# Forward DFT on sums and differences of rows n and 98 - n, in two row tiles of 50 and 49 rows

## The edit

The input of the transposes is no longer `xn` itself but a folded copy of it, `folded`, in the space of `kT`, with 113 columns per r: 0 to 49 hold the sums (0 and 49 unpaired), 64 to 112 the differences (64 unpaired), those between are zero. VectorE forms the sums in four instructions of 128x384, GpSimd the differences likewise, ScalarE copies the unpaired ones. A transpose then gives 113 rows. Each of eight groups has two DFT matmuls, of rows 0 to 49 and 64 to 112; both bring all 99 frequencies (cosine for even and sine for odd f from the first, the reverse from the second), and each group waits for both evictions of the one before. The next image's norm steps 0 to 6 follow groups 1 to 7, and steps 7 and 8 follow the loop. The spectrum is stored in rows of 4 KB instead of 8 KB, and the constant that reads it has its odd frequencies swapped.

```diff
+FOLD = 64 + NA // 2
...
+    fold = np.zeros((FOLD, NFA), np.float32)
+    fold[0:50, 0::2], fold[0:50, 1::2] = np.cos(ang)[0:50, 0::2], -np.sin(ang)[0:50, 1::2]
+    fold[64:FOLD, 1::2], fold[64:FOLD, 0::2] = np.cos(ang)[0:49, 1::2], -np.sin(ang)[0:49, 0::2]
...
-        NGROUP, LAG = 16, 4
+        NGROUP, LAG = 8, 1
...
                     if not final:
                         load_image(b + 1)
                     for s in range(4):
-                        c, half = s // 2, s % 2
                         sp.wait_ge(u_evac0, 8 * b + 2 * s + 2 + FREE)
                         sp.wait_ge(u_evac1, 8 * b + 2 * s + 2 + FREE)
-                        sp.dma_start(spec_d[:, bass.ds(b, 1), c, half * 2048:(half + 1) * 2048].rearrange("f a n -> f (a n)"),
-                                     ustage[:, s % 2].rearrange("p a n -> p (a n)")).then_inc(u_stored[s % 2], 16)
+                        sp.dma_start(spec_d[:, bass.ds(b, 1), :, s * 1024:(s + 1) * 1024].rearrange("f a c n -> f (a c) n"),
+                                     ustage[:, s % 2].rearrange("p (c a) n -> p c (a n)", c=2)).then_inc(u_stored[s % 2], 16)
 
                 for b in range(NIMG - 1):
                     whole_image(b, False)
...
                             copy_values(b, w - 2)
                     for k in range(NW - 2, NW):
                         add_positional(b, k)
+                    pool.wait_ge(normed, 14 * b + 14 + FREE)
+                    alone(pool)
+                    for g in range(4):
+                        rows = slice(8 * g, 8 * g + 8)
+                        nc.gpsimd.tensor_tensor(folded[:, rows, 65:FOLD].rearrange("p r n -> p n r"), strided[:, 1:49, rows],
+                                                strided[:, 97:49:-1, rows], ALU.subtract).then_inc(fold_diff, 1)
 
                 with pool.Fori(0, NIMG) as b:
                     whole_image(b)
...
                             project(b, k + 1)
                         norm_step(b, 1, k)
 
-                    pe.wait_ge(normed, 14 * b + 14 + FREE)
+                    pe.wait_ge(fold_ends, 2 * b + 4)
                     for t in range(8):
+                        if t % 2 == 0:
+                            pe.wait_ge(fold_sum, 4 * b + t // 2 + 1)
+                            pe.wait_ge(fold_diff, 4 * b + t // 2 + 1)
                         if t >= 4:
                             if t % 2 == 0:
                                 pe.wait_ge(ut_evac0, 4 * b + t // 2 - 1)
                             else:
                                 pe.wait_ge(ut_evac1, 4 * b + t // 2 - 1)
                         for r in range(4):
-                            t0 = 4 * t + r
-                            src = xn[:, t0:t0 + RF * (NA - 1) + 1:RF]
-                            last = nc.tensor.transpose(ps[0:NA, 4 + t % 4, r * C:(r + 1) * C], src, ident[:])
+                            last = nc.tensor.transpose(ps[0:FOLD, 4 + t % 4, r * C:(r + 1) * C], folded[:, 4 * t + r, :], ident[:])
                         last.then_inc(tr_ready, 1)
                     pe.wait_ge(ut_evac0, 4 * b + 4)
                     pe.wait_ge(ut_evac1, 4 * b + 4)
-                    for q in range(NGROUP):
-                        c, grp = q // 8, q % 8
-                        if q >= 2:
-                            if q % 2 == 0:
-                                pe.wait_ge(u_evac0, 8 * b + q // 2 + FREE)
-                            else:
-                                pe.wait_ge(u_evac1, 8 * b + q // 2 + FREE)
-                        nc.tensor.matmul(ps[0:NFA, q % 2, :], dft[:, c, :], utok[:, 4 * grp:4 * grp + 4, :],
-                                         start=True, stop=True).then_inc(dft_ready, 1)
-                        if not final and LAG <= q < LAG + NW + 2:
-                            if q == LAG:
+                    for grp in range(NGROUP):
+                        if grp:
+                            pe.wait_ge(u_evac0, 8 * b + grp + FREE)
+                            pe.wait_ge(u_evac1, 8 * b + grp + FREE)
+                        for z, rows in enumerate((slice(0, 50), slice(64, FOLD))):
+                            nc.tensor.matmul(ps[0:NFA, z, :], dft[rows, :], utok[rows, 4 * grp:4 * grp + 4, :],
+                                             start=True, stop=True).then_inc(dft_ready, 1)
+                        if not final and grp >= LAG:
+                            if grp == LAG:
                                 pe.wait_ge(x_loaded, 16 * b + 32)
-                            norm_step(b + 1, 0, q - LAG)
+                            norm_step(b + 1, 0, grp - LAG)
+                    if not final:
+                        for k in range(NGROUP - LAG, NW + 2):
+                            norm_step(b + 1, 0, k)
 
                 pe.wait_ge(x_loaded, 16)
                 for k in range(NW + 2):
...
                             exps(b, k)
                     for k in range(NW + 1):
                         norm_step(b, 1, k)
+                    act.wait_ge(normed, 14 * b + 14 + FREE)
+                    nc.scalar.activation(folded[:, :, 0:50:49], strided[:, 0:50:49, :].rearrange("p n r -> p r n"), ACT.Copy).then_inc(fold_ends, 1)
+                    nc.scalar.activation(folded[:, :, 64], strided[:, 0, :], ACT.Copy).then_inc(fold_ends, 1)
                     for t in range(1, 8, 2):
                         act.wait_ge(tr_ready, 8 * b + t + 1)
-                        nc.scalar.activation(utok[:, 4 * t:4 * t + 4, :].rearrange("p a b -> p (a b)"), ps[0:NA, 4 + t % 4, :], ACT.Copy).then_inc(ut_evac1, 1)
-                    for q in range(NGROUP):
-                        if q % 2 == 1:
-                            s = q // 4
-                            act.wait_ge(dft_ready, NGROUP * b + q + 1)
-                            act.wait_ge(u_stored[s % 2], u_free(s, b))
-                            nc.scalar.activation(ustage[:, s % 2, q % 4, :], ps[0:NFA, q % 2, :], ACT.Copy).then_inc(u_evac1, 1)
-                        if not final and LAG <= q <= LAG + NW:
-                            norm_step(b + 1, 0, q - LAG)
+                        nc.scalar.activation(utok[:, 4 * t:4 * t + 4, :].rearrange("p a b -> p (a b)"), ps[0:FOLD, 4 + t % 4, :], ACT.Copy).then_inc(ut_evac1, 1)
+                    for grp in range(NGROUP):
+                        s = grp // 2
+                        act.wait_ge(dft_ready, 16 * b + 2 * grp + 2)
+                        act.wait_ge(u_stored[s % 2], u_free(s, b))
+                        nc.scalar.activation(ustage[:, s % 2, 2 + grp % 2, :], ps[0:NFA, 1, :], ACT.Copy).then_inc(u_evac1, 1)
+                        if not final and grp >= LAG:
+                            norm_step(b + 1, 0, grp - LAG)
+                    if not final:
+                        norm_step(b + 1, 0, NW)
 
                 for k in range(NW + 1):
                     norm_step(0, 0, k)
...
                         if k + 1 < NW:
                             residual(b, k + 1)
                         norm_step(b, 1, k)
+                    dve.wait_ge(normed, 14 * b + 14 + FREE)
+                    for g in range(4):
+                        rows = slice(8 * g, 8 * g + 8)
+                        nc.vector.tensor_tensor(folded[:, rows, 1:49].rearrange("p r n -> p n r"), strided[:, 1:49, rows],
+                                                strided[:, 97:49:-1, rows], ALU.add).then_inc(fold_sum, 1)
                     for t in range(0, 8, 2):
                         dve.wait_ge(tr_ready, 8 * b + t + 1)
-                        nc.vector.tensor_copy(utok[:, 4 * t:4 * t + 4, :].rearrange("p a b -> p (a b)"), ps[0:NA, 4 + t % 4, :]).then_inc(ut_evac0, 1)
-                    for q in range(NGROUP):
-                        if q % 2 == 0:
-                            s = q // 4
-                            dve.wait_ge(dft_ready, NGROUP * b + q + 1)
-                            dve.wait_ge(u_stored[s % 2], u_free(s, b))
-                            nc.vector.tensor_copy(ustage[:, s % 2, q % 4, :], ps[0:NFA, q % 2, :]).then_inc(u_evac0, 1)
-                        if not final and LAG <= q < LAG + NW + 2:
-                            norm_step(b + 1, 0, q - LAG)
+                        nc.vector.tensor_copy(utok[:, 4 * t:4 * t + 4, :].rearrange("p a b -> p (a b)"), ps[0:FOLD, 4 + t % 4, :]).then_inc(ut_evac0, 1)
+                    dve.wait_ge(fold_diff, 4 * b + 4)
+                    dve.wait_ge(fold_ends, 2 * b + 4)
+                    for grp in range(NGROUP):
+                        s = grp // 2
+                        dve.wait_ge(dft_ready, 16 * b + 2 * grp + 1)
+                        dve.wait_ge(u_stored[s % 2], u_free(s, b))
+                        nc.vector.tensor_copy(ustage[:, s % 2, grp % 2, :], ps[0:NFA, 0, :]).then_inc(u_evac0, 1)
+                        if not final and grp >= LAG:
+                            norm_step(b + 1, 0, grp - LAG)
+                    if not final:
+                        for k in range(NGROUP - LAG, NW + 2):
```

(19 more changed lines are left out.)

## The program it belongs to

```python
x = x + conv_attention(layernorm_c(x))          # x2, 128 x 3136 per image
t = tokens(x)                                   # 3136 x 128
u = layernorm_t(t)
Uf = rfft(u, n=2*T')                            # forward transform, done here in two levels
t = t + spectral_filters(Uf) + short_filters(u) # later stages
```

## Baseline

| | before |
|---|---|
| median of three runs | 3322.06 us |
| profiled execution, time | 3321.8 us |
| its span | 3320.0 us |
| mean granted TensorE clock | 0.966 |
| PE busy | 3075.7 us (93%) |
| DVE busy | 2258.7 us (68%) |
| ACT busy | 1978.3 us (60%) |
| POOL busy | 862.2 us (26%) |
| last DFT matmul of the last image | starts at 1914.7 us |

### Profiler output for the unedited kernel

The page is one execution under the profiler, slowest core; times in us unless marked ns, Lnnn a source line. Parts: engine busy times, 40 slices in busy tenths (PEclk is TensorE's granted clock), DMA queues, the critical chain, the costliest instruction groups (busy, mean ns, idle before and its releaser), DMA issues. The chain is left out here.

```text
span 3320.0 us, 150314 instructions
## 1 busy us (share of the span) xinstructions
PE 3075.7 (93%) x63836; PEld 2357.6 (71%) x63836; DVE 2258.7 (68%) x4158; ACT 1978.3 (60%) x4218; POOL 862.2 (26%) x2722
## 2 busy tenths in 40 slices
PE   6999999989989989989999957999999999999798
PEld 3765756756747747747657613888888888888697
DVE  4876867867867858768768668666666666666344
ACT  4866866856857848748758646555555555555210
POOL 2632623513504506405316210111111111111000
PEclk9999999999999999999999977999999999999899
DMA  1221221221221222122122172233333333332697
GB/s 36 49 68 57 48 69 55 49 71 50 49 85 38 47 79 47 39 84 49 50 73 49 54 129 51 76 86 86 86 86 86 86 88 91 86 93 80 160 255 237
DMA packets 209763, 261.51 MB, mean 79 GB/s; under 512 B 28585, under 2 KB 187637, under 8 KB 200635
## 3 DMA queue, kind: packets, MB, share of 16 engines
q1 hardware_dynamic: 209083, 251.77, 27.8%
HBM read 122.23 MB, written 78.08 MB: 60 GB/s over the span
## 5 line engine op out<-in xcount | busy, mean ns | idle before, releaser
L1317 DVE COPY gf<-psb 128x512 f32<-128x512 f32 x800 | 515.7, 686 | 322.7 <-PE psb L1149 313.9
L578 ACT ACTIVATE shared<-ps,nmax 128x256 f32<-128x256 f32 x1568 | 614.4, 474 | 183.6 <-DVE nmax L661 183.6
L1256 ACT ACTIVATE gf<-psb 128x512 f32<-128x512 f32 x800 | 435.1, 595 | 442.1 <-PE psb L1149 441.8
L661 DVE TENSOR_REDUCE nmax<-ps 128x2 f32<-128x512 f32 x784 | 505.1, 685 | 167.9 <-PE ps L412 167.3
L335 POOL COPY ksel<-kT 128x64 f32 x1568 | 316.2, 243 | 658.5 <-DVE kT L692 629.7
L1149 PEld LDWEIGHTS psb<-vcur,ms 114*128 114x128 bf16 x12800 | 401.1, 98 | 77.8 <-issue 75.9
L1149 PE MATMUL psb<-vcur,ms 114*128 114x64 bf16 x12800 | 444.9, 193 | 7.8 <-issue 7.6
L424 PE MATMUL ps<-ident,shared 128*128 128x128 f32 x3136 | 438.5, 284 | 6.2 <-ACT probT L587 5.3
L424 PEld LDWEIGHTS ps<-ident,shared 128*128 128x128 f32 x3136 | 343.8, 143 | 140.5 <-issue 133.3
L347 POOL COPY vsel<-vtok 64x256 f32 x784 | 324.7, 439 | 429.9 <-PE ps L440 425.5
L587 ACT ACTIVATE probT<-ps 128x512 f32<-128x512 f32 x784 | 431.2, 618 | 3.2 <-PE ps L424 3.2
(11 more groups left out here) (131 smaller groups left out, 3662.2 us busy)
## 6 DMA issues: line engine op xcount, KB each, us to landing
vsel<-vtok SPq DMA_DIRECT2D x784, 64.0 KB, 1.9
spectrum_scratch<-shared SPq DMA_DIRECT2D x32, 792.0 KB
product_scratch<-zst SPq DMA_DIRECT2D x99, 256.0 KB, 3.3
xin<-spectrum_scratch SPq DMA_DIRECT2D x49, 512.0 KB, 5.4
mix<-const_part_join_dram SPq DMA_DIRECT2D x49, 512.0 KB, 5.0
yin<-product_scratch SPq DMA_DIRECT2D x48, 384.0 KB
xs<-in_x_dram SPq DMA_DIRECT2D x8, 1568.0 KB, 6.7
x_scratch<-xs SPq DMA_DIRECT2D x8, 1568.0 KB, 5.3
```

The source lines that it names most:

```text
L578: nc.scalar.activation(prob[:, w % 2, hp, :], ps[:, hp, 0:TOPK * WT], ACT.Exp, bias=nmax[:, w % 2, hp:hp + 1]).then_inc(exp_done, 1)
L661: nc.vector.tensor_reduce(nmax[:, w % 2, 2 * a:2 * a + 2], ps[:, 2 * a:2 * a + 2, 0:TOPK * WT], AX.X, ALU.max, negate=True).then_inc(max_d ...
L1256: nc.scalar.activation(dst, src, ACT.Copy).then_inc(g_evac1, 1)
L1317: nc.vector.tensor_copy(dst, src).then_inc(g_evac0, 1)
```

## Measured

The edit cost 0.59% of the run time.

With the change the kernel took 3341.64 us (median of six runs, 3337.24 to 3343.71), against 3320.89 us for the kernel before. The ratio is 1.0059, 95% interval [1.0047, 1.0072]: slower by 0.6%.

The account below looks back on a forecast made before the run. TensorE was taken to set the pace in the DFT stage, with its clock decisive. 7 x (1.2 - 1.6 + 2) + 1.2 + 3 = 15 us, cut to 12 us for partly hidden fold, gave 3334 us, range 3312 to 3352.

Parts of the forecast that it names:

- the clock: Projections after two thin norm steps: some 6 us at half clock, up to 3 us per image, taken as 2 us.
- the fold: Ahead of the transposes: GpSimd's first quarter 1.0 us plus 0.2 us hand-over, +1.2 us per image.
- The pair on two row tiles: DFT loop: two fp32 matmuls overlap only where neighbouring instructions use different tiles, 1.3 us against 1.88 us in sequence.
- The loop: DFT stage between two images: about 26.8 us against 28.4 us, -1.6 us per image.
- the seven woven steps: DFT loop: seven steps of DFT matmuls with norm work, 2.9 us each, put at 20.5 us together.
- the two thin steps: End of the DFT loop: two norm steps without DFT matmuls, 4 us together.
- the later quarters: Fold: the quarters after GpSimd's first were to hide behind the transposes, adding no time.
- A quarter: Fold on GpSimd: 384 elements take 1.0 us, priced from 1.13 us for 448.
- the 3 us that the forecast took off the sum: Whole kernel: part of the fold hides in the slow-clock stretch, so 15 us became 12 us.
- The last image: Its DFT loop, nothing woven in: pairs wait for both evictions, 2.25 us against 1.9 us, +3 us once.
- The strongest way to the other side: DFT loops: row tiles overlap fully (0.95 us per pair), clock holds: -17 us, 3305 us; faster by over 0.2%: chance 0.14.

## Afterwards

### Why the forecast of a loss held, and which of its sizes were off

The prediction was 3334 us, slower by 0.36%, with a range of 3312 to 3352 us. Measured were 3341.64 us, ratio 1.0059 [1.0047, 1.0072]. The direction held, and so did the two costs behind it, the clock and the fold; 12 us of loss were forecast and 20.8 us measured, and the single sizes missed by up to 9.6 us, in part against each other.

Three terms of nearly equal size make the outcome. The row tiles shortened the seven woven DFT loops by 19.2 us, the fold cost 19.2 us in eight images (13.5 ahead of the transposes, 5.7 in them), and TensorE's clock cost 19.3 us. The first two cancel, and the clock is the main cause of the loss: with it given back and the fold kept, the kernel was 12 us faster, though still slower than before (3329.92 us, ratio 1.0036 [1.0022, 1.0051]). With the fold left out and the clock not cared for it was no faster (3341.5 us); in its profiled execution two DFT loops fell to half clock, 15.6 us, which took back what the fold had cost. With the fold left out as well, giving the clock back was worth 23 us: that kernel took 3318.25 us, no different from before (ratio 1.0010 [0.9987, 1.0034]). The kernels without the fold compute another spectrum and have 34 rows instead of 49 on the second tile.

How the clock is lost: the change weaves the nine steps of the next image's normalisation into eight DFT groups instead of sixteen matmuls, so two steps in which TensorE is mostly idle (1.00 us busy in 4.00) now stand right ahead of the next image's projections. The granted clock falls to 0.50, that is 1.2 instead of 2.4 GHz, and the first projections take 7.08 us instead of 4.32: 19.3 us in seven images. Matmuls whose results nobody reads, put into those idle gaps of the changed kernel, brought the projections to 4.31 us and the kernel from 3341.6 to 3329.9 us. The old kernel, with nothing changed but that the nine steps are woven in five matmuls later, so that two of them follow its loop, had the projections at 6.34 us and took 3357.96 us. The Trainium skill (TensorE: Matmul & The Clock Gate, "What's actually happening") says that the clock is halved by default and that activity releases it; the fall after the thin steps agrees with that. Loops that stayed at 0.50 while the profile had TensorE busy for 10.00 of 10.00 us, with both matmuls of a pair on the same rows, do not; there the measurement decides.

Step by step:

- The clock was put at 2 us per image, with 3 us as its upper bound. It was 2.76 us, 7 x 0.76 = 5.3 us more in all. The projections stay slow until the clock is granted again, in the image read here between 525 and 529 us, while they started at 520.8; TensorE is busy in all of that stretch (4.00 of 4.00 us), so nearly all of the bound is paid.
- The pair on two row tiles was put at 1.3 us, on the assumption that only neighbouring instructions on different tiles overlap. It holds TensorE for 1.03 us, against 0.94 us for one matmul of 98 rows, so the overlap is nearly complete. With both matmuls on one tile the pair took 1.87 times as long at half clock (3.66 against 1.96 us, the latter with 34 rows on the second tile). The loop took 25.66 us instead of the 26.8 us forecast, so this size erred on the other side, by 1.1 us per image. Within it the seven woven steps took 18.1 us, not 20.5 (seven times the 2.9 us of the forecast is 20.3), and the two thin steps behind them 5.6 us, not 4. The Trainium skill (TensorEngine Tiling (Array Packing), "Key Properties") has different tiles executing in parallel; by that, the trace agrees.
- The fold was put at 1.2 us per image, with the later quarters hidden and a part of it lost in the slow-clock stretch. It cost 1.7 us ahead of the first transpose and 0.7 us in the transposes, 2.4 us: the term that was missed by most, 8 x 1.2 = 9.6 us. The later quarters did not hide altogether: VectorE's evictions of the transposes stand behind its four quarters, and TensorE waited 0.29 us for them halfway. A quarter took GpSimd 1.46 us, not 1.0: its price was scaled from an addition of 448 elements in 1.13 us, with other strides and another neighbour. VectorE's first quarter, issued 0.14 us ahead of GpSimd's, took 0.81 us, and the three that ran beside GpSimd throughout 1.56 us. With the fold left out these two stages took 2.0 us less per image. The Trainium skill (SBUF — State Buffer, "Who interferes with whom") says that a VectorE instruction with two SBUF inputs contends with a GpSimd instruction that reads SBUF; VectorE's 0.81 and 1.56 us agree, as far as a case without either engine alone can show it. The 2.4 us are net of whatever hid in the slow clock, so the 3 us that the forecast took off the sum for that were not there.
- The last image was put at +3 us and cost 4.3 us. Its pairs wait for both evictions, with TensorE idle between them, and there the clock fell too: a pair and its wait took 2.81 us at half clock against 1.9 us before.

With the measured terms the sum is 7 x (2.4 - 2.74 + 2.76) + 2.4 + 4.3 = 24 us, next to 26.9 us up to the last DFT matmul (of which 3.3 are the start and the first image's projections) and 20.8 us between the medians. It was luck that the forecast came as near as it did: the loop's error of 8 us one way nearly cancelled the fold's 9.6 us the other way. Without the clock's term the same sum is 4 us, so the direction rests on the clock.

The strongest way to the other side was given as full overlap of the tiles with a clock that holds, 3305 us. The overlap was there and the clock wasn't. The changed kernel with neither fold nor idle gaps had one profiled execution at 3304.9 us, the fastest of ten, but a median of 3318.25 us.

### What to carry to other kernels

A shorter loop on TensorE can cost more than it saves if other work was woven into it: count what remains to be woven, and look at which stage starts at the end, at what clock, after the thin steps that are left over. Price fold instructions from a row with the same strides and the same neighbour on the other engine. Where single executions of a variant lie over 30 us apart, as both variants without the fold did, compare the clock loop by loop before reading the difference.

### What the runs showed of the hardware that was not expected

TensorE ran at half clock while the profile called it busy all the time. With both matmuls of each pair on the same 50 rows, woven loops of 52 us ran at 0.50 almost throughout, with 10.00 of 10.00 us busy in the stretch shown; that is one execution. With pairs on 50 and 34 rows at once it was two loops of seven in the profiled execution (4.00 of 4.00 us busy, 0.50), and with 50 and 49 rows, in the change itself, none of the seven woven loops, but the last image's, which has gaps. So a full busy column does not promise the full clock. What separates the three cases was not tested.

A repeat of useless matmuls in idle gaps was worth 12 us to the changed kernel, though the projections alone gained 19 us. In the profiled execution attention was 1.2 us per image longer, with three falls of the clock near its end. That the one follows from the other isn't shown: with the fold left out the same matmuls were worth 23 us and attention took 196.8 us with and without them.
